# Cross-layer units reordered and the repeated field rows loaded in 8 KB runs: a CIN tower on one core

## Chip, core and metric

The kernel runs on one core of a Trainium2 chip. The metric is the device time of one execution in microseconds (us), as the median of several runs; smaller is better.

## What is computed

For each of 512 samples 32 embedding rows of 16 numbers are looked up, and a "compressed interaction network" of three layers is run over them. Each layer multiplies every one of the 32 fields with every channel of the layer before, sums the products with a weight matrix, adds a bias and clips at zero. Of layers 0 and 1 the first 64 channels are kept and the last 64 go on to the next layer; of layer 2 all 128 are kept. The kept channels are summed over the 16 embedding positions and go through a small dense network of three layers.

```python
z = (x0[:, :, None, :] * h[:, None, :, :]).reshape(B, F * G, E)
y = relu(einsum('oc,bce->boe', Ws[i], z) + bs[i][None, :, None])
x_keep, h = (y[:, :half, :], y[:, half:, :])     # last layer: both are y
...
z = concatenate([sum over E of all x_keep, dense_ctx], axis=1)
h = maximum(z @ W_top1 + b_top1, 0)
h = maximum(h @ W_top2 + b_top2, 0)
y = h @ W_top3
```

## The kernel before

The batch is cut into 16 chunks of 32 samples, that is 512 columns (samples times 16 positions). All data is float32. The work of a chunk `c` is layer 0, then layer (1, c), then layer (2, c). The engines run these in the order layer (1, c), layer 0 of chunk c + 1, layer (2, c), then layer (1, c + 1), and so on; each engine has its own fixed program and waits on semaphores.

**A cross layer** (1 or 2) has 32 x 64 = 2048 products per column, in 16 tiles of 128 partitions, two tiles to a unit, so 8 units. A tile holds field 2j times the 64 channels of `h` in partitions 0 to 63 and field 2j + 1 times the same channels in partitions 64 to 127. The fields come from `xrep`, which holds each field's row repeated on 64 partitions; `h` lies in PSUM. `make_unit` (L351) has VectorE multiply one unit (128 x 1024) in one instruction, L345.

**Kinds of units.** `KINDS` (L32) gives each of the 8 units a kind. A "P" unit (plain) goes to TensorE as float32: four passes over 512 columns (L476). An "S" or "D" unit is split: ScalarE rounds it to float32r as `z_high` (`make_high`, L549), and product minus `z_high` is `z_low`. TensorE then runs six cheaper passes, four with `z_high` (L453, L455) and two with `z_low` (L466). For an "S" unit GpSimd makes `z_low` (L296) from a copy in SBUF (`z_whole`, a ring of 3). For a "D" unit VectorE makes it (L370) from a copy in PSUM (`z_psum`, a ring of 2), two units after the multiplication (`LAG`). In the last chunk's layer 2 the D units are S units. TensorE takes the units in order, the low part of a split unit three units later (`LOW_LAG`), and what is left behind the last unit.

**Around it.** ScalarE empties the PSUM sum of each layer: for layers 0 and 1 two writes of `h` and one of `kept` (`evacuate`, L546). In its layer (2, c) program the evacuation of layer 0 of chunk c + 1 stands behind the second split unit (`j == 1`, L612); in layer (1, c) that of layer (2, c - 1) stands there. VectorE can start layer (2, c) only when `h` of layer 1 is there, which needs the end of TensorE's layer (1, c). Between the cross layers VectorE makes `rest_whole` (L329, layer 0's products of fields that are 16 apart) and two layer-0 units (L338), and sums two kept tiles (L390, L396). GpSimd's program is: the lows of layer (1, c), the low part of `rest_whole` (L287), eight indirect gathers for chunk c + 2 (L280), the lows of layer (2, c).

**Loads.** SyncE issues, per chunk and in one queue: `store_x0`, which writes the gathered rows to a DRAM buffer once the gathers have landed (L224), `load_rot` (L238 to L241), which reads them back in rotated order for layer 0 and waits for VectorE's layer 0 of the chunk before, and `load_xrep`, four transfers of 1 MB in two parts of 8 tiles, each part in two halves of 64 partitions. Each part has a semaphore; `make_layer` waits for it at units 0 and 4 of layer 1. `load_xrep(c)` waits until VectorE has multiplied layer (2, c - 2). Below, T stands for the start of VectorE's first multiplication of a layer (2, c).

Of the kernel before, what the change touches and what calls it, by code (L numbers as in the profile page):

```python
# [12 lines left out]
P = 128  # L13
FIELDS = 32
EMB = 16
HALF = 64
COLS = 512
# [7 lines left out]
CROSS_TILES = FIELDS * HALF // P  # L25
UNIT = 2
UNITS = CROSS_TILES // UNIT
# [1 line left out]

KINDS = "PSDSDSPP"  # L32
SPLIT_UNITS = [k for k in range(UNITS) if KINDS[k] != "P"]
PLAIN_UNITS = [k for k in range(UNITS) if KINDS[k] == "P"]
SPLITS = len(SPLIT_UNITS)
# [5 lines left out]
SPLIT_RING = 5  # L41
LAG = 2
LOW_LAG = 3
XREP_PARTS = 2


def kind_of(layer, c, k, chunks):

    if layer == 2 and c == chunks - 1 and KINDS[k] == "D":
        return "S"  # L50
    return KINDS[k]


def cin_tower(nc, ids, table, w0a, w0b, w0_rest, w1, w2, biases, dense,
# [10 lines left out]
    x0_dram = nc.dram_tensor("x0_rows", (chunks, ROWS, COLS), F32, kind="Internal").ap()  # L65
# [30 lines left out]
    with ExitStack() as ctx:  # L96
# [15 lines left out]
        xrep = sb("xrep", [P, 2, CROSS_TILES, COLS])  # L112
# [94 lines left out]
        def _(sp):  # L207
# [37 lines left out]
            def load_xrep(c):  # L245
                u = c % 2
                if c >= 2:
                    sp.wait_ge(plain_made, plains_to[2, c - 2])
                    sp.wait_ge(split_made, splits_to[2, c - 2])
                per = CROSS_TILES // XREP_PARTS  # L250
                for q in range(XREP_PARTS):
                    for half in range(2):
                        win = x0_dram[c][2 * per * q + half:2 * per * q + half + 1, :]
                        src = bass.AP(tensor=win.tensor, offset=win.offset,
                                      ap=[[0, HALF], [2 * COLS, per], [1, COLS]])
                        sp.dma_start(xrep[HALF * half:HALF * (half + 1), u, per * q:per * (q + 1), :],
                                     src).then_inc(xrep_loaded[u][q], 16)

            for c in range(chunks):
                store_x0(c)  # L260
# [367 lines left out]
def _laid_out(inputs):  # L628

    import numpy as np  # L630

    f = {k: np.asarray(v) for k, v in inputs.items()}
    a = {}
    tables = [f[f"tbl_{i}"] for i in range(FIELDS)]
    starts = np.cumsum([0] + [t.shape[0] for t in tables[:-1]])
    batch = f["ids"].shape[0]
    chunks = batch // SAMPLES


    rows = f["ids"].T.reshape(FIELDS, chunks, QUARTER, LOOKUPS).transpose(0, 2, 1, 3).reshape(P, -1)  # L640
    offsets = np.repeat(starts.astype(rows.dtype), QUARTER * LOOKUPS).reshape(P, LOOKUPS)
    a["ids"] = np.concatenate([rows, offsets], axis=1)
    a["table"] = np.concatenate(tables, axis=0)


    w0 = f["L0_rec_W0"].reshape(P, FIELDS, FIELDS)
    g, k, t = np.meshgrid(np.arange(FIELDS), np.arange(QUARTER), np.arange(PAIR_TILES), indexing="ij")
    other = (g + PAIR_TILES * k + t) % FIELDS
    a["w0a"] = w0[:, g, other].reshape(P, P, PAIR_TILES).transpose(1, 2, 0)
    w0b = w0[:, other, g]  # L650
    w0b[:, :, 0, 0] = 0
    a["w0b"] = w0b.reshape(P, P, PAIR_TILES).transpose(1, 2, 0)

    g = np.arange(FIELDS)
    a["w0_rest"] = w0[:, g, (g + FIELDS // 2) % FIELDS].T
    for i in (1, 2):

        w = f[f"L0_rec_W{i}"].reshape(P, UNITS, UNIT, P).transpose(3, 1, 2, 0)
        a[f"w{i}"] = w[:, PLAIN_UNITS + SPLIT_UNITS]
    a["biases"] = np.stack([f[f"L0_rec_b{i}"] for i in range(3)], axis=1)  # L660
    a["dense"] = f["dense_ctx"].T
    a["top1"] = f["W_top1"]
    a["top1_bias"] = f["b_top1"].reshape(-1, P).T
    a["top2"] = f["W_top2"].reshape(-1, P, f["W_top2"].shape[1]).transpose(1, 0, 2)
    a["top2_bias"] = f["b_top2"].reshape(-1, P).T
    a["top3"] = f["W_top3"].reshape(-1, P).T
    return {k: np.ascontiguousarray(v) for k, v in a.items()}
# [16 lines left out]
```

## Time and profile before

| | us |
|---|---|
| median of 3 runs (lowest, highest) | 556.98 (556.0, 557.79) |
| the profiled execution | 557.7 |
| its span in the trace | 555.9 |
| TensorE busy in the span | 490.7 (88%) |
| VectorE busy | 448.5 (81%) |
| GpSimd busy | 394.1 (71%) |
| ScalarE busy | 271.7 (49%) |
| mean granted TensorE clock | 0.96 |

The span goes from the first instruction to the last; the 1.8 us between it and the execution's own time lie around it. Engines: PE is TensorE's matmul, PEld its weight load, DVE VectorE, ACT ScalarE, POOL GpSimd, SPq the queue of SyncE. A name such as L345 is a line of the kernel before. In a row of the timeline the first number is the start, the second the duration, both in us, and square brackets hold the idle time of the engine before it and what ended it.

### The profile page before, as it was taken

To read this page: it belongs to the slowest core of one execution; us is meant where nothing else is said; L and a number is where in the kernel's file an instruction comes from. 1 tells how busy PE (TensorE), PEld (TensorE's weight loads), DVE (VectorE), ACT (ScalarE), POOL (GpSimd) and SP (SyncE) were. 2 spreads that over 40 slices of the span, in tenths; PEclk is the share of its full clock that TensorE was granted. 3 is DMA by queue.
4 is the path that set the end of the run, shared out by engine and by line. 5 is a ranking of instruction groups with operands and counts; after the bars stand their busy time and mean duration, and the time that the engine had idled before them with its cause. 6 is when DMAs were issued, how large, how long until landed. Compare 5 with 4: busy or idle time off the path is not lost.

```text
span 555.9 us, 4672 instructions
## 1 busy us (share of the span) xinstructions
PE 490.7 (88%) x1540; PEld 299.1 (54%) x1540; DVE 448.5 (81%) x411; ACT 271.7 (49%) x338; POOL 394.1 (71%) x247
## 2 busy tenths in 40 slices
PE   0247898998989898989989898989999898989998
PEld 0124564655656565646556565656565565656463
DVE  2337898989898998979797988979797989988520
ACT  3133646446464556465554636564564545464412
POOL 6714878678886878678778868787787878645440
PEclk9978999899989998999989899999999898999799
DMA  6797969796989979696969789696969698892000
GB/s 206 177 212 198 209 170 203 177 218 141 235 160 224 188 186 207 175 210 170 211 145 229 149 215 196 178 205 169 204 164 220 127 232 180 213 197 75 1 0 0
DMA packets 51898, 96.98 MB, mean 174 GB/s; under 512 B 5409, under 2 KB 10753, under 8 KB 51874
## 3 DMA queue, kind: packets, MB, share of 16 engines
q1 hardware_dynamic: 47778, 95.62, 77.4%
q0 software_dynamic: 4096, 1.06, 1.5%
q8 instruction: 12, 0.20, 0.2%
q14 instruction: 12, 0.10, 0.1%
HBM read 95.09 MB, written 1.57 MB: 174 GB/s over the span
## 4 chain that ended last, share of the span: by engine, by line
PE 66%; DVE 10%; ACT 8%; issue 7%; DMA 5%; POOL 1%; SPq 1%
PE y L476 25%; PE y L466 14%; PE y L453 12%; PE y L455 11%; DMA xrep<-x_rows 4%; ACT h L546 4%; DVE z_psum L345 3%; DVE z_plain L345 3%; DVE z_whole L345 3%; ACT z_high L549 3%; ACT kept L546 2%; POOL gathered L280 1%; PE h L534 1%; PE z_psum L510 1%; PE z_psum L503 1%
## 5 line engine op out<-in xcount | busy, mean ns | idle before, releaser
L296 POOL TENSOR_TENSOR z_low<-z_whole,z_high 128x1024 fp32r<-128x1024 f32 x98 | 232.5, 2395 | 81.1 <-ACT z_high L549 80.9
L476 PE MATMUL y<-z_plain,w_plain 128*128 128x512 f32 x384 | 182.2, 597 | 7.0 <-DVE z_plain L345 7.0
L453 PE MATMUL y<-z_high,w_high 128*128 128x512 f32 x320 | 145.9, 456 | 30.3 <-ACT z_high L549 30.3
L345 DVE TENSOR_TENSOR z_plain<-xrep,h 128x1024 f32<-128x1024 f32 x96 | 115.0, 1211 | 51.9 <-ACT h L546 43.2
L549 ACT ACTIVATE z_high<-z_whole 128x1024 fp32r<-128x1024 f32 x98 | 103.1, 1052 | 104.4 <-DVE z_whole L345 104.2
L280 POOL DMA_INDIRECT gathered<-table,idx x128 | 125.5, 980 | 36.9 <-issue 36.6
L455 PE MATMUL y<-z_high,w_low 128*128 128x512 f32 x320 | 132.4, 414 | 0.0
L466 PE MATMUL y<-z_low,w_high 128*128 128x512 f32 x320 | 123.5, 484 | 0.0
L345 DVE TENSOR_TENSOR z_whole<-xrep,h 128x1024 f32<-128x1024 f32 x98 | 118.4, 1210 | 2.4 <-POOL z_low L296 2.4
L476 PEld LDWEIGHTS y<-z_plain,w_plain 128*128 128x128 f32 x384 | 73.0, 190 | 65.8 <-issue 58.3
L453 PEld LDWEIGHTS y<-z_high,w_high 128*128 128x128 f32 x320 | 64.0, 200 | 61.9 <-ACT z_high L549 42.7
L466 PEld LDWEIGHTS y<-z_low,w_high 128*128 128x128 f32 x320 | 62.9, 197 | 39.6 <-issue 29.7
L439 PE MATMUL y<-z_plain,w_sb 128*128 128x512 f32 x128 | 59.3, 607 | 24.9 <-DVE z_plain L338 24.9
L345 DVE TENSOR_TENSOR z_psum<-xrep,h 128x1024 f32<-128x1024 f32 x62 | 75.8, 1222 | 5.7 <-DMA xrep<-x_rows 5.7
L370 DVE TENSOR_TENSOR z_low<-z_psum,z_high 128x1024 fp32r<-128x1024 f32 x62 | 75.4, 1216 | 0.8 <-ACT z_high L549 0.2
L455 PEld LDWEIGHTS y<-z_high,w_low 128*128 128x128 f32 x320 | 64.1, 200 | 18.3 <-issue 6.6
L546 ACT ACTIVATE h<-y,bias_sb 64x512 f32<-64x512 f32 x64 | 41.7, 652 | 62.5 <-PE y L466 52.9
L549 ACT ACTIVATE z_high<-z_psum 128x1024 fp32r<-128x1024 f32 x62 | 63.2, 1020 | 7.3 <-DVE z_psum L345 4.7
L549 ACT ACTIVATE rest_parts<-rest_whole 32x512 fp32r<-32x512 f32 x48 | 30.2, 629 | 56.4 <-DVE rest_whole L329 55.6
L439 PEld LDWEIGHTS y<-z_plain,w_sb 128*128 128x128 f32 x128 | 24.8, 195 | 50.3 <-issue 48.4
L287 POOL TENSOR_TENSOR rest_parts<-rest_whole,rest_parts 32x512 fp32r<-32x512 f32 x16 | 35.4, 2211 | 19.3 <-ACT rest_parts L549 19.3
L546 ACT ACTIVATE kept<-y,bias_sb 64x512 f32<-64x512 f32 (+1 forms) x48 | 32.8, 683 | 32.4 <-PE y L466 31.6
(30 smaller groups left out, 150.4 us busy)
## 6 DMA issues: line engine op xcount, KB each, us to landing
xrep<-x_rows SPq DMA_DIRECT2D x64, 1024.0 KB, 18.2
rot<-x_rows SPq DMA_DIRECT2D x32, 512.0 KB, 5.7
rot<-x_rows SPq DMA_DIRECT2D x16, 256.0 KB, 3.1
gathered<-table,idx POOLq DMA_INDIRECT x128, 8.5
rest_rot<-x_rows SPq DMA_DIRECT2D x16, 128.0 KB, 2.1
z_whole<-w SPq DMA_DIRECT2D x2, 640.0 KB, 5.8
x_rows<-gathered SPq DMA_DIRECT2D x16, 64.0 KB, 1.5
xrep<-top SPq DMA_DIRECT2D x2, 512.0 KB, 4.1
```

Of the source, the lines that this page charges most:

```text
L280: nc.gpsimd.indirect_dma_start(out=gathered[:, u, q * EMB:(q + 1) * EMB], out_offset=None, in_=table, in_offset=bass.IndirectOffsetOnAxis( ...
L287: nc.gpsimd.tensor_tensor(out=rest_parts[0:FIELDS, :], in0=rest_whole[:], in1=rest_parts[0:FIELDS, :].bitcast(F32), op=ALU.subtract).then_ ...
L296: nc.gpsimd.tensor_tensor(out=z_low[:, no % SPLIT_RING, :, :], in0=z_whole[:, whole_no[layer, c, k] % WHOLE_RING, :, :], in1=z_high[:, no ...
L345: return nc.vector.tensor_tensor(out=to, in0=xrep[:, c % 2, UNIT * k:UNIT * (k + 1), :], in1=h[layer - 1][:].unsqueeze(1).to_broadcast([P, ...
L370: nc.vector.tensor_tensor(out=z_low[:, no % SPLIT_RING, :, :], in0=z_psum[:, psum_no[layer, c, k] % PSUM_RING, :, :], in1=z_high[:, no % S ...
L439: last = nc.tensor.matmul(acc[:], w0_sb[:, UNIT * k + t, :], z_plain[:, no % PLAIN_RING, t, :], start=k + t == 0, stop=False)
L453: nc.tensor.matmul(y_of(layer, c)[:], w_high[layer][:, j, t, :], z_high[:, no % SPLIT_RING, t, :], start=False, stop=False)
L455: nc.tensor.matmul(y_of(layer, c)[:], w_low[layer][:, j, t, :], z_high[:, no % SPLIT_RING, t, :], start=False, stop=False)
L466: last = nc.tensor.matmul(y_of(layer, c)[:], w_high[layer][:, j, t, :], z_low[:, no % SPLIT_RING, t, :], start=False, stop=end and t == UN ...
L476: last = nc.tensor.matmul(y_of(layer, c)[:], w_plain[layer][:, j, t, :], z_plain[:, no % PLAIN_RING, t, :], start=k + t == 0, stop=False)
L546: return nc.scalar.activation(dst, src, ACT.Relu, bias=bias)
L549: return nc.scalar.activation(dst, src, ACT.Copy)
```

## The change

Two things. First, `KINDS` becomes `"PSPSDSDP"`: units 0, 2, 7 are plain, 1, 3, 5 are GpSimd's (S), 4 and 6 are VectorE's (D). Before, 0, 6, 7 were plain, 1, 3, 5 were S, and 2 and 4 were D. There are as many units of each kind as before. Second, tile j now pairs field j (partitions 0 to 63) with field 16 + j (64 to 127), so the rows that one partition wants lie next to each other in DRAM: `load_xrep` reads four rows as one run of 8 KB instead of single rows of 2 KB, in four parts of 4 tiles with a semaphore each. The host lays out the weights of layers 1 and 2 to match.

```diff
-KINDS = "PSDSDSPP"
+KINDS = "PSPSDSDP"
...
-XREP_PARTS = 2
+XREP_PARTS = 4
...
                 per = CROSS_TILES // XREP_PARTS
                 for q in range(XREP_PARTS):
                     for half in range(2):
-                        win = x0_dram[c][2 * per * q + half:2 * per * q + half + 1, :]
-                        src = bass.AP(tensor=win.tensor, offset=win.offset,
-                                      ap=[[0, HALF], [2 * COLS, per], [1, COLS]])
-                        sp.dma_start(xrep[HALF * half:HALF * (half + 1), u, per * q:per * (q + 1), :],
-                                     src).then_inc(xrep_loaded[u][q], 16)
+                        row = CROSS_TILES * half + per * q
+                        win = x0_dram[c][row:row + 1, :]
+                        src = bass.AP(tensor=win.tensor, offset=win.offset, ap=[[0, HALF], [1, per * COLS]])
+                        dst = xrep[HALF * half:HALF * (half + 1), u, per * q:per * (q + 1), :]
+                        sp.dma_start(dst.rearrange("p j n -> p (j n)"), src).then_inc(xrep_loaded[u][q], 16)
...
-        w = f[f"L0_rec_W{i}"].reshape(P, UNITS, UNIT, P).transpose(3, 1, 2, 0)
+        w = f[f"L0_rec_W{i}"].reshape(P, 2, CROSS_TILES, HALF).transpose(1, 3, 2, 0).reshape(P, UNITS, UNIT, P)
         a[f"w{i}"] = w[:, PLAIN_UNITS + SPLIT_UNITS]
```

VectorE, layer (2, 0), with what each instruction waits for. `z_plain` is a P unit, `z_whole` an S unit, `z_psum` a D unit. Before:

```order
L345 TENSOR_TENSOR z_plain<-xrep,h 128x1024 [waits plain_used,h1_ready]
L345 TENSOR_TENSOR z_whole<-xrep,h 128x1024 [waits low_made_pool]
L345 TENSOR_TENSOR z_psum<-xrep,h 128x1024 [waits low_made_dve]
L345 TENSOR_TENSOR z_whole<-xrep,h 128x1024 [waits low_made_pool]
L345 TENSOR_TENSOR z_psum<-xrep,h 128x1024 [waits low_made_dve]
L370 TENSOR_TENSOR z_low<-z_psum,z_high 128x1024 [waits high_made]
L345 TENSOR_TENSOR z_whole<-xrep,h 128x1024 [waits low_made_pool]
L345 TENSOR_TENSOR z_plain<-xrep,h 128x1024 [waits plain_used]
L370 TENSOR_TENSOR z_low<-z_psum,z_high 128x1024 [waits high_made]
L345 TENSOR_TENSOR z_plain<-xrep,h 128x1024 [waits plain_used]
```

The same place of the changed kernel, whose lines stand two further down:

```order
L347 TENSOR_TENSOR z_plain<-xrep,h 128x1024 [waits plain_used,h1_ready]
L347 TENSOR_TENSOR z_whole<-xrep,h 128x1024 [waits low_made_pool]
L347 TENSOR_TENSOR z_plain<-xrep,h 128x1024 [waits plain_used]
L347 TENSOR_TENSOR z_whole<-xrep,h 128x1024 [waits low_made_pool]
L347 TENSOR_TENSOR z_psum<-xrep,h 128x1024 [waits low_made_dve]
L347 TENSOR_TENSOR z_whole<-xrep,h 128x1024 [waits low_made_pool]
L347 TENSOR_TENSOR z_psum<-xrep,h 128x1024 [waits low_made_dve]
L372 TENSOR_TENSOR z_low<-z_psum,z_high 128x1024 [waits high_made]
L347 TENSOR_TENSOR z_plain<-xrep,h 128x1024 [waits plain_used]
L372 TENSOR_TENSOR z_low<-z_psum,z_high 128x1024 [waits high_made]
```

A plain unit has moved from seventh to third place, both D units have moved two units later, and the layer now ends with a low part.

ScalarE at the start of layer (2, 0), where the two writes of `h` and the one of `kept` empty layer 0 of chunk 1. Before:

```order
L549 ACTIVATE z_high<-z_whole 128x1024
L549 ACTIVATE z_high<-z_psum 128x1024
L546 ACTIVATE h<-y,bias_sb 64x512 x2
L546 ACTIVATE kept<-y,bias_sb 64x512
L549 ACTIVATE z_high<-z_whole 128x1024
L549 ACTIVATE z_high<-z_psum 128x1024
```

And of the changed kernel:

```order
L551 ACTIVATE z_high<-z_whole 128x1024 x2
L548 ACTIVATE h<-y,bias_sb 64x512 x2
L548 ACTIVATE kept<-y,bias_sb 64x512
L551 ACTIVATE z_high<-z_psum 128x1024
L551 ACTIVATE z_high<-z_whole 128x1024
L551 ACTIVATE z_high<-z_psum 128x1024
```

The evacuation still stands behind the second split unit, but that is now unit 3 instead of unit 2.

SyncE's issues for chunk 0 and the first of chunk 1. Before:

```order
L224 DMA x_rows<-gathered 128x128
L225 DMA x_rows<-gathered 64x128
L238 DMA rest_rot<-x_rows 32x2x512
L239 DMA rot<-x_rows 128x1x512
L241 DMA rot<-x_rows 128x1x1024 x2
L256 DMA xrep<-x_rows 64x8x512 x4
```

And of the changed kernel:

```order
L224 DMA x_rows<-gathered 128x128
L225 DMA x_rows<-gathered 64x128
L238 DMA rest_rot<-x_rows 32x2x512
L239 DMA rot<-x_rows 128x1x512
L241 DMA rot<-x_rows 128x1x1024 x2
L259 DMA xrep<-x_rows 64x2048 x8
```

The order is the same; four transfers of 64 x 8 rows of 2 KB have become eight of 64 rows of 8 KB.

## Rows read from the trace of the kernel before

**Rows 1.** Stretches: busy us of PE, PEld, DVE, ACT, POOL (instructions); PEclk, DMA share, GB/s.

```profile
58.90:88.73 29.83, 28.06 (x94) 17.36 (x93) 27.07 (x26) 16.44 (x21) 24.18 (x17) 1.00 0.88 189
88.73:120.14 31.41, 29.64 (x94) 18.56 (x93) 28.19 (x26) 16.33 (x21) 23.71 (x15) 0.95 0.93 197
...
sum 459.75, PE 433.01 PEld 269.63 DVE 414.42 ACT 243.81 POOL 352.28; mean PE 28.87 PEld 17.98 DVE 27.63 ACT 16.25 POOL 23.49
```

**Rows 2.** Who waited for whom: us in total, times, longest.

```profile
PE y L453 <- ACT z_high L549: 30.3, 17, 3.2
DVE z_psum L345 <- DMA xrep<-x_rows: 5.7, 3, 4.5
```

**Rows 3.** Timeline, TensorE, the resumption after its idle time, here and one period earlier.

```profile
250.13 0.50 PE L453 MATMUL y<-z_high,w_high 128*128 128x512 f32 x1 [1.77 <-ACT z_high L549]
252.08 0.62 PE L466 MATMUL y<-z_low,w_high 128*128 128x512 f32 x2
...
279.93 0.50 PE L453 MATMUL y<-z_high,w_high 128*128 128x512 f32 x1 [1.77 <-ACT z_high L549]
```

**Rows 4.** Timeline, ScalarE, layer (2, c) that starts at T = 272.31: evacuation, next `z_high`.

```profile
276.89 1.33 ACT L546 ACTIVATE h<-y,bias_sb 64x512 f32<-64x512 f32 x2
...
278.83 1.04 ACT L549 ACTIVATE z_high<-z_whole 128x1024 fp32r<-128x1024 f32 x1
```

**Rows 5.** Timeline, VectorE: rest of the period T = 242.51, start of T = 272.31.

```profile
242.51 1.22 DVE L345 TENSOR_TENSOR z_plain<-xrep,h 128x1024 f32<-128x1024 f32 x1 [2.89 <-ACT h L546]
...
265.15 0.82 DVE L329 TENSOR_TENSOR rest_whole<-rest_rot 32x512 f32<-32x512 f32 x1
...
272.31 1.22 DVE L345 TENSOR_TENSOR z_plain<-xrep,h 128x1024 f32<-128x1024 f32 x1 [2.89 <-ACT h L546]
273.45 1.21 DVE L345 TENSOR_TENSOR z_whole<-xrep,h 128x1024 f32<-128x1024 f32 x1
```

**Rows 6.** Timeline, ScalarE and VectorE: `h` for layer (1, 0), that layer, layer 0, first T.

```profile
30.56 1.33 ACT L546 ACTIVATE h<-y,bias_sb 64x512 f32<-64x512 f32 x2 [8.37 <-PE y L445]
...
36.19 1.22 DVE L345 TENSOR_TENSOR z_plain<-xrep,h 128x1024 f32<-128x1024 f32 x1 [8.70 <-DMA xrep<-x_rows]
...
45.32 1.23 DVE L345 TENSOR_TENSOR z_psum<-xrep,h 128x1024 f32<-128x1024 f32 x1 [4.52 <-DMA xrep<-x_rows]
...
54.45 1.81 DVE L338 TENSOR_TENSOR z_plain<-rot 128x1024 f32<-128x1024 f32 x1 [0.42 <-DMA rot<-x_rows]
58.90 1.22 DVE L345 TENSOR_TENSOR z_plain<-xrep,h 128x1024 f32<-128x1024 f32 x1 [2.64 <-ACT h L546]
```

**Rows 7.** Chain of work that ended last: one plain unit on TensorE.

```profile
285.47 1.72 PE y L476 x4
```

**Rows 8.** Timeline, GpSimd: first gather of two chunks, and the lows behind.

```profile
239.72 0.96 POOL L280 DMA_INDIRECT gathered<-table,idx  x1 [0.16 <-issue]
...
249.44 7.08 POOL L296 TENSOR_TENSOR z_low<-z_whole,z_high 128x1024 fp32r<-128x1024 f32 x3
...
269.52 0.96 POOL L280 DMA_INDIRECT gathered<-table,idx  x1 [0.16 <-issue]
```

**Rows 9.** Stretches: `rot` loading, `xrep` loading, the end of `xrep`'s load.

```profile
262.00:264.00 2.00, 2.00 (x11) 1.64 (x10) 2.00 (x2) 0.93 (x1) 2.00 (x2) 1.00 1.01 366
276.00:284.00 8.00, 6.22 (x21) 4.45 (x20) 8.00 (x8) 5.66 (x7) 7.37 (x6) 0.81 1.07 199
284.00:285.00 1.00, 1.00 (x5) 0.81 (x4) 1.00 (x2) 0.00 (x0) 1.00 (x1) 0.80 0.52 106
```

**Rows 10.** Timeline, TensorE in layer (1, 0), behind the wait for the second part.

```profile
47.66 0.50 PE L453 MATMUL y<-z_high,w_high 128*128 128x512 f32 x1 [3.18 <-ACT z_high L549]
```

**Rows 11.** Timeline, SyncE's queue: the stores behind the gathers, two chunks.

```profile
256.05 0.34 SPq L224 DMA_DIRECT2D x_rows<-gathered  x1
...
286.36 0.34 SPq L224 DMA_DIRECT2D x_rows<-gathered  x1
```

**Rows 12.** Page, DMA issues: count and median us to landing.

```profile
gathered<-table,idx POOLq DMA_INDIRECT x128, 8.5
```

## Prediction

> **What bounds the kernel now.** I read the stretches from one T to the next first. There are 15 periods in 459.75 us, 30.65 on average, and in them TensorE is busy 433.0, VectorE 414.4, GpSimd 352.3 [rows 1]. So TensorE is nearest to the bound, with about 1.8 us idle per period. Periods come in two lengths: 7 of about 29.8 with the granted clock at 1.00, and 8 of about 31.4 with a mean of 0.95, in which TensorE is busy 1.6 longer for the same 94 matmul records [rows 1]. In the short ones TensorE runs at 2.4 GHz throughout; in the long ones it falls to 1.2 GHz for a while.
>
> The list of waits says where TensorE stands: 30.3 us in 17 waits of L453 for `z_high` [rows 2]. In a period it is one wait of 1.77 [rows 3], early in layer (2, c): the four `z_high` passes (H below) of units 1 and 2 are through, and ScalarE makes unit 3's `z_high` only behind the evacuation of layer 0, 1.94 long (276.89 to 278.83) [rows 4]. In the long period the clock falls soon after this wait. VectorE too waits, 2.89 before T, for `h` [rows 5], but that is TensorE's length of layer (1, c) seen from VectorE: it has that much to spare. The rest is a start, T of chunk 0 at 58.90 [rows 6], and a tail of 37 us behind the last T, 518.65 (58.90 + 459.75).
>
> I follow the period that starts at T = 272.31, and then price the start.
>
> **1. The wait for `z_high` in layer (2, c).** VectorE's instructions start 1.13 to 1.14 apart [rows 5]. After the change the evacuation stands behind unit 3. VectorE starts that unit at 272.31 + 3 x 1.13 = 275.70 and ends 1.21 later; ScalarE's `z_high` takes 1.04 more and ends at 278.0, the evacuation until 279.95, unit 4's `z_high` until 281.0, TensorE at 281.05. TensorE was idle from 279.93 - 1.77 = 278.16; it now has plain unit 2 between the two H, 1.72 [rows 7], so it is idle from 279.88. The wait is 1.17 instead of 1.77: **minus 0.60 a period**, and a clean period is 29.8 - 0.6 = 29.2.
>
> **2. GpSimd, who was just in time.** The first low part is wanted by TensorE behind unit 4's H, before and after. Before it was read at 252.08, and GpSimd had it at 249.44 + 7.08 / 3 = 251.80 [rows 3, 8]. GpSimd's chain does not shrink with the period: from T to `rest_whole` 265.15 - 242.51 = 22.64 [rows 5], plus 0.4 since VectorE's last low of the layer now waits for unit 6's `z_high` (three behind the evacuation, 0.93 apart: 282.9, against a turn at 272.31 + 9 x 1.13 = 282.5); from there to the first gather 269.52 - 265.15 = 4.37; gathers 249.44 - 239.72 = 9.72; one low 2.36 [rows 5, 8]. Sum 39.5, so it is ready at 39.55 - p in the next period of length p. TensorE wants it at 281.05 plus one H, 1.0 (252.08 - 250.13 is two, 0.24 a pass) [rows 3]: T + 9.75. It waits 29.8 - p, so p = 29.2 + 29.8 - p, **p = 29.5** on average. The next two lows come 2.36 apart and TensorE reaches them 2.4 and more apart, so they add nothing. Fourteen periods have gathers ahead: 14 x 29.5 + 29.2 = 442.2, against 459.75: minus 17.5 if the clock holds.
>
> **3. The clock.** A wait of 1.77 was followed by half clock in 8 of 15 periods. With 1.17 alone I expect none; but in some periods GpSimd's wait stands 1 us behind it, up to 0.8 more. I take one fall in 15, 1.6 us [rows 1]. Steady part: **minus 15.9**. Bounds: none falls, minus 17.5; all 8 stay, minus 4.7.
>
> **4. The end of a layer.** The D low of unit 6 is now VectorE's last of the layer and TensorE's too. VectorE has it at 282.9 + 1.2 = 284.1; TensorE needs it at about 287.4, four us later. In layer (1, c) VectorE is further ahead still. Cost nil; if the cover of 3 us were gone, each us would cost 1 us in each of 31 layers. VectorE gains no instruction: 20 multiplications and lows per period as before. In the last layer all splits are GpSimd's and TensorE comes to it late, behind the dense work: nil.
>
> **5. The loads.** Are 8 KB runs faster? While `rot` loads, in runs up to 4 KB into 128 partitions, the queue moves 366 GB/s; while `xrep` loads, in 2 KB runs into 64 partitions at a time, 199 [rows 9]. Both differences could be the cause, so the price has two ends: nothing, or nearly twice the rate. I take nothing, since both transfers of a part still go into 64 partitions one after the other, and the DMA share is full at either rate.
>
> The Trainium skill, page "SBUF — State Buffer", section "Door 1: The DMA port swizzle", says that a transfer into partitions 0 to 63 reaches 8 of the 16 ports, some 218 GB/s at most however long it is. By that rule the run length buys nothing, and the trace's 199 agrees with it.
>
> In the steady part the load is hidden either way: VectorE's three waits of a `z_psum` unit for `xrep` are 5.7 us, 4.5 of them in the start [rows 2]. SyncE issues 8 instead of 4, still behind the same two waits, with the transfer queued behind itself; nil.
>
> **6. The start.** Here the load binds. Part 0 of `xrep(0)` lands at 36.19, part 1 at 45.32 [rows 6], so 4.6 a quarter: 31.6, 36.2, 40.8, 45.3. VectorE has `h` at 30.56 + 1.33 = 31.9 [rows 6]. Now the last quarter leaves it two multiplications, two lows and P7, at 45.3 unit 6, 46.5, 47.6, 48.7 to 49.9, instead of 45.32 + 6 x 1.13 = 52.1. From 47.66 [rows 10] to 57.4 (`h` takes 1.5 before T) TensorE took 9.7 for two H, two plain units and five lows (0.96, 1.72, 0.48 each), 7.8, and a wait of 0.4; the other 1.5 is half clock. Now it has one H, one plain unit and four lows from there, 4.6, plus the same 1.5: 53.8, T = 55.3. VectorE's layer 0 waits for `rot(1)`, 54.45 before; that store queues behind `xrep(0)` and comes no later, so it is done by 55.7 at most. **Minus 3.5**, bounds 0 (if `rot(1)` slips) and 10 (next part).
>
> **Sum.** 557.7 - 15.9 - 3.5 = 538.3 for the profiled execution; the median of before is 0.7 lower: **537.6 us**. Tail unchanged.
>
> **Rivals.**
>
> *Loads twice as fast.* For it: 366 against 199. `xrep(0)` is then in by about 36, VectorE runs from 32.0 in one go to 43.3, TensorE ends near 47.5, T at 49: 6.5 more. **531.** Against: 64 partitions stay.
>
> *The clock falls as often as before.* The two waits together reach 2.0 us in some periods, more than 1.77. Seven more falls, 11.2: **549.** Against: the wait that precedes every fall in this trace is 1.77, and on average it becomes 1.5.
>
> *The gathers are held until `xrep` has loaded.* A gather takes 8.5 to land in the median [rows 12], with `xrep` in flight. If longer runs ahead of it hold it until the load ends, the loop store, `rot`, `xrep`, gathers landed, store closes on itself: from the store at 256.05 to the end of the load, about 284.6 [rows 9, 11], 28.6, plus the 1.7 from there to the next store, 286.36: 30.3 a period, and `rot(1)` slips at the start. 557.0 - 14 x 0.35 - 1.4 is about **551**.
>
> The Trainium skill, page "DMA: Bandwidth & Descriptors", section "Queues, rings and completion order", says that an engine drains a whole packet of one ring before it turns to the next; that speaks against this change, and no row here shows runs of 8 KB.
>
> *Slower: the gathers land well behind the load.* Same loop, but the last gather needs more after the load's end, since they were all held. Each us costs 14. With 3.3 us instead of 1.7 a period is 31.9: 14 x (31.9 - 30.65) = plus 17, **573**; it is slower than before from 2.3 us on (period 30.9, with the gain of the start gone too).
>
> *No change.* A wait of the old length returns elsewhere, say on the low of unit 6: **556.**
>
> **Chances.** Forecast 0.50, faster loads 0.11, clock 0.11, held gathers 0.10, no change 0.06, slower 0.12. A measurement of this kernel tells 0.3%, 1.7 us, from nothing. The range 529 to 552 takes in the first four, and the bounds of steps 3 and 6. Faster: 0.82, same 0.06, slower 0.12.
>
> **What would show it.** Step 1: TensorE's wait (now L455) for `z_high` about 1.2 in layer (2, c). Step 2: small waits of L468 for GpSimd's `z_low`, periods near 29.5. Step 3: PEclk at 1.00 in nearly all periods. Step 5: `xrep` stretches near 200 GB/s. Step 6: first T near 55.5. Wrong if the periods stay above 30.3, or if VectorE waits for `rot` or `xrep` in the steady part.

## The result, and the profile after

The changed kernel takes **539.52 us** (median of 4 runs, 535.46 to 547.71) against 556.74 of the kernel before (4 runs beside it, 556.0 to 557.79). The ratio is **0.9665**, 95% interval 0.9606 to 0.9724. The interval leaves out the run of 547.71, in which TensorE's granted clock was 0.975, lower than in the other three (0.984 to 0.994). The profiled execution is the one of 535.46, with a span of 533.6.

The table splits both spans at T, the start of layer (2, c) on VectorE, as the prediction did.

| us | before | after | difference | predicted |
|---|---|---|---|---|
| first T | 58.90 | 55.20 | -3.70 | -3.5 |
| 15 periods | 459.75 | 444.57 | -15.18 | -15.9 |
| behind the last T | 37.25 | 33.83 | -3.42 | 0 |
| span | 555.9 | 533.6 | -22.3 | -19.4 |

Stretches from T to T, the columns of [rows 1]:

```profile
55.20:84.72 29.52, 29.38 (x93) 18.20 (x94) 27.91 (x26) 15.56 (x20) 24.06 (x15) 0.94 0.90 214
...
202.96:232.58 29.62, 28.36 (x94) 17.29 (x93) 26.95 (x25) 16.23 (x21) 24.12 (x16) 1.00 0.81 192
232.58:262.07 29.49, 28.32 (x94) 17.28 (x93) 26.95 (x26) 16.23 (x21) 24.04 (x15) 1.00 0.82 196
262.07:291.95 29.88, 28.40 (x94) 17.28 (x93) 27.11 (x26) 16.23 (x21) 24.41 (x17) 1.00 0.86 202
291.95:322.43 30.48, 29.31 (x97) 17.72 (x96) 26.98 (x25) 16.91 (x21) 24.54 (x16) 1.00 0.77 179
...
sum 444.57, PE 425.56 PEld 260.13 DVE 403.12 ACT 240.94 POOL 350.91; mean PE 28.37 PEld 17.34 DVE 26.87 ACT 16.06 POOL 23.39
```

No period behind the first has a clock below 1.00, where 8 of 15 had a mean of 0.95 before. TensorE's busy time falls by 7.4 (433.0 to 425.6) and its idle time within the periods from 26.7 (459.75 - 433.01) to 19.0.

The list of waits, which answers to [rows 2]:

```profile
PE y L455 <- ACT z_high L551: 19.6, 18, 2.2
DVE z_plain L340 <- DMA rot<-x_rows: 18.8, 13, 3.1
PEld y L468 <- POOL z_low L298: 8.2, 22, 1.0
DVE z_psum L347 <- DMA xrep<-x_rows: 4.4, 2, 2.2
```

The timeline of TensorE at T = 262.07, which answers to [rows 3]:

```profile
270.79 0.50 PE L455 MATMUL y<-z_high,w_high 128*128 128x512 f32 x1 [1.17 <-ACT z_high L551]
...
272.29 0.74 PE L468 MATMUL y<-z_low,w_high 128*128 128x512 f32 x2 [0.30 <-POOL z_low L298]
```

The wait for `z_high` is 1.17, and 1.5 us behind it stands a new one for GpSimd's first low, 0.30 here and at most 0.55 in this execution. In the page `xrep` now lands in 14.5 us for 512 KB, and a gather still needs 8.6, as in [rows 12]:

```profile
xrep<-x_rows SPq DMA_DIRECT2D x128, 512.0 KB, 14.5
...
gathered<-table,idx POOLq DMA_INDIRECT x128, 8.6
```

VectorE at the start, which answers to [rows 6]: a wait per quarter, and T behind the second half of `rot(1)`, not behind `h`.

```profile
39.48 1.23 DVE L347 TENSOR_TENSOR z_psum<-xrep,h 128x1024 f32<-128x1024 f32 x1 [2.25 <-DMA xrep<-x_rows]
...
43.99 1.23 DVE L347 TENSOR_TENSOR z_psum<-xrep,h 128x1024 f32<-128x1024 f32 x1 [2.16 <-DMA xrep<-x_rows]
...
54.06 1.23 DVE L340 TENSOR_TENSOR z_plain<-rot 128x1024 f32<-128x1024 f32 x1 [3.14 <-DMA rot<-x_rows]
55.20 1.21 DVE L347 TENSOR_TENSOR z_plain<-xrep,h 128x1024 f32<-128x1024 f32 x1
```

TensorE before and at the first T, where layer (1, 0) ends and layer 0's second product is waited for; its granted clock from 56 to 58 is 0.51:

```profile
49.78 1.32 PE L468 MATMUL y<-z_low,w_high 128*128 128x512 f32 x5
...
55.34 3.13 PE L441 MATMUL y<-z_plain,w_sb 128*128 128x512 f32 x4 [2.38 <-DVE z_plain L340]
```

The wait that the prediction had not seen in the steady part is the one for `rot`: 18.8 us in 13. The question to the experiments was therefore which of two things sets the periods now: GpSimd's row of gathers and lows, as step 2 says, or the loads.

### The profile page after: what moved, and what is told of

Its sections match the earlier page's. It is cut to its first block, busy times and chain, and to the rows that moved or that the text cites. A ratio compares the mean times of both kernels' runs of the same rounds, so it can differ in the third digit from the quotient of the medians.

```text
span 533.6 us, 4766 instructions
## 1 busy us (share of the span) xinstructions
PE 479.3 (90%) x1540; PEld 287.5 (54%) x1540; DVE 436.7 (82%) x411; ACT 269.6 (51%) x338; POOL 392.4 (74%) x247
## 2 busy tenths in 40 slices
DMA packets 28346, 96.98 MB, mean 182 GB/s; under 512 B 6433, under 2 KB 11777, under 8 KB 20130
## 4 chain that ended last, share of the span: by engine, by line
PE 30%; DVE 23%; POOL 16%; DMA 13%; issue 11%; ACT 5%; SPq 1%; DVEq 0%
POOL gathered L282 12%; PE y L478 10%; DVE z_whole L347 7%; PE y L468 7%; DVE z_plain L347 6%; PE y L455 5%; DMA gathered<-table,idx 5%; DVE z_low L372 5%; PE y L457 5%; DMA rot<-x_rows 5%; DMA x_rows<-gathered 3%; DVE z_psum L347 3%; POOL rest_parts L289 2%; POOL z_low L298 2%; ACT h L548 2%
## 5 line engine op out<-in xcount | busy, mean ns | idle before, releaser
L455 PE MATMUL y<-z_high,w_high 128*128 128x512 f32 x320 | 151.8, 474 | 19.7 <-ACT z_high L551 19.6
L282 POOL DMA_INDIRECT gathered<-table,idx x128 | 129.7, 1013 | 36.9 <-issue 36.6
L457 PE MATMUL y<-z_high,w_low 128*128 128x512 f32 x320 | 126.2, 394 | 0.0
L468 PE MATMUL y<-z_low,w_high 128*128 128x512 f32 x320 | 104.3, 440 | 1.8 <-POOL z_low L298 1.7
L455 PEld LDWEIGHTS y<-z_high,w_high 128*128 128x128 f32 x320 | 60.4, 189 | 55.3 <-ACT z_high L551 35.6
L441 PE MATMUL y<-z_plain,w_sb 128*128 128x512 f32 x128 | 61.4, 623 | 26.8 <-DVE z_plain L340 26.8
L468 PEld LDWEIGHTS y<-z_low,w_high 128*128 128x128 f32 x320 | 58.7, 189 | 33.0 <-issue 15.3
L457 PEld LDWEIGHTS y<-z_high,w_low 128*128 128x128 f32 x320 | 60.7, 190 | 23.7 <-issue 11.9
L340 DVE TENSOR_TENSOR z_plain<-rot 128x1024 f32<-128x1024 f32 x32 | 40.8, 1283 | 19.0 <-DMA rot<-x_rows 18.8
L289 POOL TENSOR_TENSOR rest_parts<-rest_whole,rest_parts 32x512 fp32r<-32x512 f32 x16 | 30.3, 1892 | 34.1 <-ACT rest_parts L551 34.1
## 6 DMA issues: line engine op xcount, KB each, us to landing
xrep<-x_rows SPq DMA_DIRECT2D x128, 512.0 KB, 14.5
```

The lines of the kernel that those rows point to most:

```text
L282: nc.gpsimd.indirect_dma_start(out=gathered[:, u, q * EMB:(q + 1) * EMB], out_offset=None, in_=table, in_offset=bass.IndirectOffsetOnAxis( ...
L289: nc.gpsimd.tensor_tensor(out=rest_parts[0:FIELDS, :], in0=rest_whole[:], in1=rest_parts[0:FIELDS, :].bitcast(F32), op=ALU.subtract).then_ ...
L441: last = nc.tensor.matmul(acc[:], w0_sb[:, UNIT * k + t, :], z_plain[:, no % PLAIN_RING, t, :], start=k + t == 0, stop=False)
L455: nc.tensor.matmul(y_of(layer, c)[:], w_high[layer][:, j, t, :], z_high[:, no % SPLIT_RING, t, :], start=False, stop=False)
L457: nc.tensor.matmul(y_of(layer, c)[:], w_low[layer][:, j, t, :], z_high[:, no % SPLIT_RING, t, :], start=False, stop=False)
L468: last = nc.tensor.matmul(y_of(layer, c)[:], w_high[layer][:, j, t, :], z_low[:, no % SPLIT_RING, t, :], start=False, stop=end and t == UN ...
```

## The experiments

Diffs are against the changed kernel. In each block the median stands first, then the ratio to the kernel before, run beside it on the same chip. "Sum" is the 15 periods of the profiled execution.

### Halves of the change

**The order alone**, with the loads of before:

```diff
-XREP_PARTS = 4
+XREP_PARTS = 2
...
-                        row = CROSS_TILES * half + per * q
-                        win = x0_dram[c][row:row + 1, :]
-                        src = bass.AP(tensor=win.tensor, offset=win.offset, ap=[[0, HALF], [1, per * COLS]])
+                        win = x0_dram[c][2 * per * q + half:2 * per * q + half + 1, :]
+                        src = bass.AP(tensor=win.tensor, offset=win.offset,
+                                      ap=[[0, HALF], [2 * COLS, per], [1, COLS]])
...
-        w = f[f"L0_rec_W{i}"].reshape(P, 2, CROSS_TILES, HALF).transpose(1, 3, 2, 0).reshape(P, UNITS, UNIT, P)
+        w = f[f"L0_rec_W{i}"].reshape(P, UNITS, UNIT, P).transpose(3, 1, 2, 0)
```

> Only the new order of the units; fields still paired (2j, 2j + 1), loads as before in 2 parts with 2 KB runs. Theory (the order gives the steady gain, the loads only the start): TensorE's wait for z_high in layer (2, c) is 1.17 us instead of 1.77 and the periods are near 29.6, so 15 us of the 17 stay; the start keeps its wait for the second part, first T about 57 to 58. 540 to 543 us. Rival (the 8 KB runs carry the gain by freeing the DMA queue): the periods stay near 30.3 or more, 550 us or more.

Measured 544.66, 0.9828 (0.9758 to 0.9898), just above the 540 to 543 expected. First T 59.46, sum 448.15, which is 5.9 above the 442.2 of step 2. One period has a fall of the clock (31.75), and VectorE waits 17.9 us in 14 for `rot`; how much is owed to which, this run does not tell.

**The loads alone**: `KINDS = "PSDSDSPP"`.

> Only the new loads (8 KB runs, four parts, fields j and 16 + j); the units in the old order. Theory: the periods stay at 29.8 and 31.4 with waits of 1.77 for z_high and falls of the clock; the start is 3 to 4 us shorter. 551 to 554 us. Rival (the loads carry the gain): 545 us or less, periods below 30.2.

Measured 552.68, 0.9935 (0.9905 to 0.9964). First T 56.19, sum 460.17, periods of 29.8 and 31.4 as before, TensorE's wait for `z_high` 30.5 in 18. The loads give the start and nothing in the periods; the order gives the periods and nothing at the start. The two gains alone, 11.44 and 3.42, come to 14.9, and both changes together gave 18.5 in the same set; the 3.6 between them are less than the spread of the runs of one kernel (5.6 for the changed one) and are not explained.

**Four parts in 2 KB runs**: `XREP_PARTS` stays 4, the source pattern is that of before.

> New order and four parts with a semaphore each, but fields paired (2j, 2j + 1) as before, so runs of 2 KB. Theory (run length buys nothing or a few per cent, the parts buy the start): within 2 us of the changed kernel, 538 to 542, first T near 55 to 56. Rival (long runs matter): xrep loads at 199 GB/s as before, VectorE waits longer for rot, 543 us or more.

Measured 538.46, 0.9693 (0.9655 to 0.9731). First T 55.25, sum 445.84. Stretches of this kernel at the start, then of the changed one, while `xrep(0)` loads:

```profile
32.00:36.00 4.00, 2.52 (x6) 1.16 (x7) 2.58 (x3) 1.68 (x2) 0.54 (x1) 1.00 1.06 228
36.00:40.00 4.00, 3.41 (x10) 1.54 (x9) 2.07 (x2) 1.06 (x1) 2.61 (x2) 1.00 1.07 230
```

```profile
32.00:36.00 4.00, 2.60 (x7) 1.24 (x8) 3.33 (x3) 1.59 (x2) 0.62 (x1) 1.00 1.03 229
36.00:40.00 4.00, 3.47 (x11) 1.54 (x9) 1.75 (x3) 1.06 (x1) 3.35 (x2) 1.00 1.02 227
```

The last figure is GB/s: the same at 2 and at 8 KB. The run length buys nothing; what helps the start is the number of parts.

**The changed kernel again**, on this chip:

> The changed kernel once more, as a measure of its spread beside the others. 536 to 541 us; the runs differ by how often the clock falls.

Measured 537.58, 0.9667 (0.9612 to 0.9723); its runs lie between 534.99 at a clock of 0.997 and 540.63 at 0.984. The profiled one (540.63) has two periods of 31.7. Stretches, and TensorE's timeline in the first of the two:

```profile
231.53:260.78 29.25, 28.07 (x94) 17.42 (x93) 26.86 (x25) 16.23 (x21) 23.70 (x15) 1.00 0.83 211
260.78:292.45 31.67, 29.82 (x94) 18.48 (x93) 26.86 (x25) 16.33 (x21) 26.26 (x18) 0.95 0.83 198
```

```profile
269.50 0.50 PE L455 MATMUL y<-z_high,w_high 128*128 128x512 f32 x1 [1.17 <-ACT z_high L551]
...
271.38 1.22 PE L468 MATMUL y<-z_low,w_high 128*128 128x512 f32 x2 [0.68 <-POOL z_low L298]
272.41 0.63 PE L455 MATMUL y<-z_high,w_high 128*128 128x512 f32 x1
```

Behind 1.17 and 0.68 a pass takes 0.63 instead of 0.39: the clock is at 1.2 GHz. The second such period has 1.17 and 0.70. But two other periods of the same execution have 1.17 and 0.75, and 1.17 and 0.70, and the clock does not fall there (30.28 and 30.25 long). So the stacked pair makes a fall possible and does not settle it.

### Is it the loads?

**`xrep` into 128 partitions at a time**, one transfer per part; partition p of tile j then holds field (p // 4 + j) mod 32, and the weights and VectorE's wait are changed to match:

```diff
-                    for half in range(2):
-                        row = CROSS_TILES * half + per * q
-                        win = x0_dram[c][row:row + 1, :]
-                        src = bass.AP(tensor=win.tensor, offset=win.offset, ap=[[0, HALF], [1, per * COLS]])
-                        dst = xrep[HALF * half:HALF * (half + 1), u, per * q:per * (q + 1), :]
+                    win = x0_dram[c][per * q:per * q + 1, :]
+                    src = bass.AP(tensor=win.tensor, offset=win.offset,
+                                  ap=[[COLS, FIELDS], [0, QUARTER], [1, per * COLS]])
+                    dst = xrep[:, u, per * q:per * (q + 1), :]
...
```

> The changed kernel with xrep loaded in one transfer of 1 MB into all 128 partitions per part instead of two into 64: partition p of tile j holds field (p // 4 + j) mod 32, the weights laid out to match, runs still 8 KB. Theory (the 64 partitions cap the rate, not the run length): xrep's load at 350 GB/s or more, first T near 49, VectorE's waits for rot in the steady part gone, periods 29.2 to 29.9: 527 to 531 us. Rival (the rate is capped by the reading of rows by many partitions or by the queue): 200 to 230 GB/s, 536 to 541 us.

Measured 537.3, 0.9646 (0.9572 to 0.972): no better than the change. Stretches at the start, at the beginning of the steady part, and the landing times:

```profile
28.00:30.00 2.00, 1.28 (x4) 0.38 (x2) 0.00 (x0) 0.66 (x2) 0.00 (x0) 1.00 1.00 422
...
46.18:80.71 34.53, 31.09 (x94) 19.29 (x93) 26.96 (x26) 16.32 (x21) 27.53 (x19) 0.90 0.65 243
...
80.71:109.89 29.18, 28.00 (x94) 17.44 (x93) 26.86 (x25) 16.23 (x21) 22.45 (x14) 1.00 0.55 199
109.89:140.17 30.28, 28.38 (x94) 17.29 (x93) 26.86 (x26) 16.24 (x21) 25.19 (x17) 1.00 0.54 192
```

```profile
xrep<-x_rows SPq DMA_DIRECT2D x64, 1024.0 KB, 11.2
...
gathered<-table,idx POOLq DMA_INDIRECT x128, 2.4
```

The load is nearly twice as fast, 422 GB/s, T comes 9.0 us earlier (46.18), and no wait for `rot` is left in the steady part. Yet the periods are 29.2 and 30.3 by turns, a mean of 29.73, where the changed kernel has 29.68 in the periods with gathers ahead. So **the waits for `rot` do not set the periods**; they stood where VectorE would else have waited for `h`. The 9.0 us went into the first period (34.53, 5.0 more than in the changed kernel) and into two falls of the clock (31.7, together 2.9); two falls stand in the second set's profile of the changed kernel too, so these are not the load's for certain. In the first period:

```profile
55.95 11.70 POOL L297 TENSOR_TENSOR z_low<-z_whole,z_high 128x1024 fp32r<-128x1024 f32 x5
```

```profile
58.36 1.22 PE L467 MATMUL y<-z_low,w_high 128*128 128x512 f32 x2 [2.27 <-POOL z_low L297]
59.38 0.63 PE L454 MATMUL y<-z_high,w_high 128*128 128x512 f32 x1
```

GpSimd ends its eight gathers only at 55.95, 9.8 after T (5.6 in the next period, 8.2 and 7.1 by turns in most later ones), and TensorE waits 2.27 and then runs at half clock.

**The same in 2 KB runs**, 16 transfers of 256 KB:

> As the one with 128 partitions, but one transfer of 256 KB per tile, so runs of 2 KB. Theory (run length buys little): still above 330 GB/s, first T 49 to 51, 528 to 533 us. Rival (long runs matter): back to about 200 to 250 GB/s and 536 us or more.

Measured 536.66, 0.9617 (0.9544 to 0.9691), the load at 386 to 389 GB/s, first T 46.99, sum 453.07. The width counts and the run length hardly: 422 against 388 at 128 partitions, and nothing at 64.

### Is it GpSimd's row?

**Half of the gathers** from chunk 2 on: `for q in range(LOOKUPS // 2)`, and SyncE's wait to match. This kernel leaves out half of the look-ups, and so computes something else.

> The changed kernel with only 4 of the 8 gathers per chunk from chunk 2 on; the other rows keep what an earlier chunk left there. Theory (GpSimd's chain, rest_whole to gathers to first low, sets part of the period, and the gathers' landing sets when rot comes): no wait of L468 for GpSimd, no wait for rot, every period 29.2 or 29.3, sum of the 15 near 438 instead of 444.6: 530 to 533 us. Rival (GpSimd and the loads have slack): no change, 536 to 541.

Measured 529.73, 0.9513 (0.9439 to 0.9587), sum 438.12, every period behind the first at 29.18 to 29.23, and no wait of TensorE for GpSimd. It is what a clean period was predicted to be, 29.2.

**All the gathers, in three places**, where GpSimd stands idle. `gathers(c, first, last)` issues the look-ups from `first` up to, but not including, `last` of chunk c:

```diff
             for c in range(chunks):
+                early = 2 if c else 7
+                gathers(c + 2, 0, early)
                 make_lows(1, c)
+                gathers(c + 2, early, early + 1)
                 if c + 1 < chunks:
                     make_rest_low(c + 1)
-                if c + 2 < chunks:
-                    for q in range(LOOKUPS):
-                        gather(c + 2, q)
+                gathers(c + 2, early + 1, LOOKUPS)
                 make_lows(2, c)
```

> The changed kernel with GpSimd's gathers for chunk c + 2 issued in three places, two ahead of its lows of layer (1,c) and one behind them, where it stands idle (2.9 and 2.1 us in the spread kernel's rows), and only five behind rest_low; in chunk 0, where it idles 9 us, seven ahead, one behind. All eight are done, so the computation is whole. Theory (the eight gathers in a row hold the first low of layer (2,c), as the run with half the gathers gave 438.1 us for the 15 periods): periods 29.2 to 29.4, their sum 438 to 440, no wait of TensorE for GpSimd over 0.3 us, time 529 to 533. Rival (DMA: it was the halved traffic of rows that helped, or VectorE's waits for rot set the periods): sum 443 to 447 as with the change, time 535 to 540. Rival (the early gathers push layer 1's lows late): TensorE waits for z_low in layer 1, time 540 or more.

Measured **530.28**, 0.9526 (0.9497 to 0.9555), four runs within 0.65 us. Stretches and waits:

```profile
200.91:230.11 29.20, 28.03 (x94) 17.44 (x93) 26.86 (x26) 16.23 (x21) 24.46 (x16) 1.00 0.83 204
...
sum 438.51, PE 420.64 PEld 261.45 DVE 400.06 ACT 240.94 POOL 348.97; mean PE 28.04 PEld 17.43 DVE 26.67 ACT 16.06 POOL 23.26
```

```profile
PE y L460 <- ACT z_high L556: 20.5, 19, 2.0
DVE z_plain L345 <- DMA rot<-x_rows: 7.6, 5, 2.4
```

GpSimd is as busy as before (349.0 against 350.9), but it is in time, and the two are told apart: not how much it does, but what stands ahead of the first low. No wait of TensorE for GpSimd is left, and in the 15 periods the wait of 1.17 alone was never followed by a fall of the clock.

**The later evacuation**: in ScalarE's loop of layer 2 `if j == 1` becomes `if j == 2`, so that the third pair no longer waits behind it.

> The changed kernel with layer 0's evacuation in layer (2, c) behind ScalarE's third split unit instead of the second. Theory (two bounds lie almost together): TensorE's wait for z_high there shrinks from 1.17, but it then waits that much longer for GpSimd's first low part (wanted at T + 8.6 instead of T + 9.75, ready at 39.55 minus the period), so periods stay near 29.5: 536 to 540 us. Rival (GpSimd has slack, the wait for z_high is all): about 1.1 us less per period, 520 to 524 us.

Measured 539.98, 0.9688 (0.9606 to 0.9769), sum 447.31. The waits:

```profile
PE y L468 <- POOL z_low L298: 17.4, 11, 2.2
```

The wait for `z_high` shrinks to 4.1 in 5, and the one for GpSimd takes its place, longer (0.9 to 2.2) and with three falls. ScalarE's delay was the cover of GpSimd's.

### Both cures

> xrep loaded to 128 partitions at a time (one transfer per part, 8 KB runs) and the gathers in three places as in the run before it. Theory: the spread load starts the first period at 46.2 us and no later wait for rot is left, and the gathers' new places take away what the first period (34.5 us, TensorE 2.3 us for z_low behind eight gathers and then at half clock) gave back: first period 29.2 to 29.6, sum 438 to 441, time 519 to 525. Rival (what the first period loses is the clock alone, for another reason): first period 33 to 35, time 527 to 532. Rival (a quicker start is always given back): 535 to 538.

Measured **523.38**, 0.9403 (0.9372 to 0.9434); sum 438.01, all periods 29.2. This time the quicker load is kept. Of the 7.0 between the spans of this kernel and the one with the gathers in three places alone (521.5 and 528.5) 4.8 are the earlier first T (49.65 against 54.45) and 0.5 the periods. The other 1.7 stand behind the last T, where the clock fell in the one execution and not in the other. The first T, though, is at 49.65, not 46.2.

> The run before it with the evacuation of layer 0 behind the third split unit of layer 2 rather than behind the second, so that TensorE's third pair of high products does not wait for ScalarE. Theory (after GpSimd's chain is out of the way the wait of 1.17 us for z_high is the bound, and it goes): the wait for GpSimd that appeared when this was tried alone (17.4 us) does not come back in full; periods 28.0 to 28.8, sum 421 to 432, time 503 to 516. Rival (GpSimd's lows are still just behind: 5 gathers, rest_low and six lows are 27 us of a period of 28): TensorE waits for z_low 0.5 to 1 us a period, periods 29, time 518 to 523. Rival (the evacuation a unit later makes h late, and VectorE starts layer (1,c+1) late): VectorE's wait for h up by 1 us, no gain.

Measured **520.19**, 0.9328 (0.9293 to 0.9364); sum 435.15, periods 29.0. The theory asked for 28.0 to 28.8 and fell: the wait moved on by one unit, 0.95 in front of the fourth `z_high`, 1.17 - 0.95 = 0.2 gained a period. The rival with periods of 29 and 518 to 523 us has the numbers right, but not the wait: none of TensorE for `z_low` stands there.

The last run asks for the 3.4 us of the first T:

```diff
-                early = 2 if c else 7
+                early = 2
```

> The kernel with the spread load, the gathers in three places and the later evacuation, except that in chunk 0 too only two gathers, not seven, stand ahead of GpSimd's lows of layer (1,0). Theory (seven gathers at 25 to 35 us lie beside layer 0 of chunk 0, its h comes 2.3 us later and the clock falls behind it: first period start 49.7 instead of 46.2): the first period starts at 46.3 to 47.5, the five gathers behind rest_low end at about 53 and TensorE waits for z_low under 0.5 us, so the first period is 29.0 to 30, sum 435 to 436, time 516 to 518.5. Rival (the start was late for another reason, such as the spread of the clock): start 49 to 50, time 520 as before. Rival (five gathers behind rest_low still hold the first low, as eight did): first period over 31, time 518.5 to 521.

Measured 522.06 (517.14 to 524.74), 0.9344 (0.9291 to 0.9398): with the run before it within the uncertainty. First T 50.62, first period 29.00. So five gathers are few enough in the first period too, and the theory on the start fell. The timeline of VectorE, GpSimd and TensorE at the start, and a stretch behind it:

```profile
25.17 1.76 DVE L344 TENSOR_TENSOR z_plain<-rot 128x1024 f32<-128x1024 f32 x1 [0.44 <-DMA rot<-x_rows]
...
26.01 1.76 POOL L281 DMA_INDIRECT gathered<-table,idx  x1 [0.16 <-issue]
...
24.88 6.12 PE L445 MATMUL y<-z_plain,w_sb 128*128 128x512 f32 x8 [24.88 <-DVE z_plain L344]
```

```profile
32.00:36.00 4.00, 2.00 (x3) 0.99 (x4) 3.36 (x3) 2.27 (x3) 0.00 (x0) 0.65 0.62 231
```

In the spread kernel without early gathers TensorE started layer 0 at 23.98, 0.9 sooner, since `rot` had landed sooner, before any early gather was issued. TensorE's eight passes took 5.08 there and take 6.12 here, and the clock was 1.00 at 32 to 36, not 0.65. The 0.9 and the 1.04 are the 2.0 by which `h` is later; the rest is the clock. The early gathers are not shown to cause it, and two things speak against them. In the kernel with 64-partition loads and seven early gathers in the same place `h` is ready at 31.2, no later than in the changed kernel (31.8), and its clock is at 1.00 from 32 to 36. And in kernels without any early gather the eight passes took 5.07 to 6.29. Why the spread kernels with early gathers start 3.5 to 4.4 late stays open.

## Why the prediction was right, and where not

It said 537.6 us, 19.4 less than its profiled execution of before. Measured were 539.5 and 537.6 in two sets, 17.2 and 18.5 less than before beside them; the profiled executions differ by 22.3.

**Step 1, the wait for `z_high`**: right. 1.17 as worked out, and clean periods of 29.18 to 29.23, behind the first, in the kernels with half the gathers and with the gathers in three places, against 29.2.

**Step 2, GpSimd**: right in mechanism, and nearly in size. One chain, from T to the first low of the next layer (2, c):

```profile
232.58 1.22 DVE L347 TENSOR_TENSOR z_plain<-xrep,h 128x1024 f32<-128x1024 f32 x1 [0.99 <-ACT h L548]
...
241.28 1.22 DVE L372 TENSOR_TENSOR z_low<-z_psum,z_high 128x1024 fp32r<-128x1024 f32 x1 [0.69 <-ACT z_high L551]
...
256.00 0.67 DVE L331 TENSOR_TENSOR rest_whole<-rest_rot 32x512 f32<-32x512 f32 x1
```

```profile
259.10 1.98 POOL L282 DMA_INDIRECT gathered<-table,idx  x1 [0.16 <-issue]
...
269.85 7.10 POOL L298 TENSOR_TENSOR z_low<-z_whole,z_high 128x1024 fp32r<-128x1024 f32 x3
```

It is 269.85 + 7.10 / 3 - 232.58 = 39.6 long; over 13 periods it is 39.0 to 39.8, and 39.5 was predicted. The parts moved against each other: VectorE's is 23.42, not 23.04, since its low waits 0.69 for `z_high` and not 0.4, while the first gather comes 3.1 behind `rest_whole` instead of 4.37 and the row of gathers takes 10.7 instead of 9.72. The 13 periods behind the first that have gathers ahead average 29.68 (385.84 / 13), against 29.5, with waits for `z_low` where they were expected. The chain is the binding one, as the run with half the gathers and the one with all of them in three places show: 438.1 and 438.5, where 15 clean periods of 29.2 are 438.0.

**Step 3, the clock**: one fall was taken and the profiled execution has one, but by luck: it is in the first period and stands behind TensorE's wait of 2.38 for layer 0's product at 55.34, not behind the two waits that the step counted. The second set's execution has two, both behind these, so the number varies from run to run and with it the time, by about 1.5 us a fall (31.7 against 30.3 for a long period without one). The rival "the clock falls as often" was right that the two waits together, 1.17 and 0.7, can bring a fall, but not that it would come to 8.

**Step 4**: right; no wait of TensorE stands at the D low of unit 6.

**Step 5, the loads**: right that runs of 8 KB buy nothing. **What failed is the sentence "in the steady part the load is hidden either way"** as far as it covers `rot`. The prediction looked at `xrep` alone there, and set as a mark of its being wrong that VectorE waits for `rot`. It did, 18.8 us in 13 waits, one of them the 30.48 period:

```profile
320.07 1.25 DVE L340 TENSOR_TENSOR z_plain<-rot 128x1024 f32<-128x1024 f32 x1 [2.56 <-DMA rot<-x_rows]
```

VectorE goes from there to T at 322.43 with no wait for `h`. Other such waits, such as 1.21 in the period before T = 262.07, are followed by a wait for `h` still. The price is small. In the period of 30.48 the next one is 29.21, since GpSimd's low is then in time; TensorE, behind the late T, waits 0.19 for VectorE, 0.17 for `z_high` and then 1.39 instead of 1.17, 0.6 in all. And the spread kernel, without a wait for `rot`, has 29.73 a period where it does not fall, no less than the 29.68 here. So most of the 444.57 - 442.2 = 2.4 by which the sum is over the prediction is not the price of `rot`; where it comes from is not resolved. Order alone, in 2 parts, has the same waits (17.9 in 14), so they are not the new loads' doing. That they come from the shorter period, with a loop of gather, store and load that did not shrink, is argued only; they shrink to 7.6 in 5 where the gathers are in three places.

On the rate the trace agrees with the Trainium skill, page "SBUF — State Buffer", section "Door 1: The DMA port swizzle": the page gives about 218 GB/s for 64 partitions and 436 for 128. In the stretches here that hold loads into 64 partitions the core moved 199 to 233 GB/s at either run length, all its transfers counted, and in those into 128 it moved 386 to 430.

**Step 6, the start**: the number is right, 55.20 against 55.3, but not the path that it was summed along, so that is luck. The sum had TensorE end layer (1, 0) at 53.8 and `h` set T. TensorE ended it at 51.1 (49.78 + 1.32), and `h` was there at 52.5 (ScalarE's two writes start at 51.20 and take 1.33). What T waited for was `rot(1)`, whose product started only at 54.06; the prediction had it as a bound, 55.7. That the parts shorten the start, and not the run length, is shown by the kernel with 2 KB runs, 55.25.

**Tail unchanged**: -3.4 in the profiled execution, but this is the execution and not the change. The two rows of dense work (L503 and L510 before, L505 and L512 after) took 4.46 and 5.93 in the chain before, where the clock was at 0.63 and 0.69, and 3.62 and 3.42 now, at 1.00. In the second set's execution of the same kernel they take 3.95 and 6.44, and 37.2 us lie behind its last T, as before:

```profile
500.18 3.95 PE z_psum L505 x8
504.13 6.44 PE z_psum L512 x8
```

It is not step 3's cause either: before, TensorE was busy without a gap from 505 on when the clock fell near 520. What makes the clock fall there stays open. So the 3.4 in the 22.3 between the profiled executions are not owed to the change, and the medians, 17.2 and 18.5 apart, are the fairer measure.

**The held gathers** (551 and 573) did not come: gathers land in 8.6 as before. By the rule of the Trainium skill, page "DMA: Bandwidth & Descriptors", section "Queues, rings and completion order", longer packets should have held them longer. The packets did become longer (28346 instead of 51898 for the same 96.98 MB); the median moved by 0.1.

## What to carry to other kernels

When a wait goes, the next one is often an engine that was just in time, and its own row (here 9.7 us of gathers issued ahead of the first low) has to be shortened at the place where it is awaited, not in its total: moving three issues into idle gaps was worth 7 to 9 us, as much as halving their number. A faster load and a later evacuation were each worth nothing until that was done, and 7 and 3 us behind it, about 5 of the 7 by the earlier first T. So a cure that shows nothing alone is tried again behind the one that removes the binding wait, before it is dropped.

## What the runs showed of the hardware

- A gather beside loads into 64 partitions lands in 6.2 to 8.6 us in the median of a kernel (8.5 before, 8.6 after, 6.2 with the loads alone), and in 2.4 or 2.5 beside the same bytes into 128 partitions. The DMA share of the periods, the first and the last aside, is 0.77 to 0.89 in the changed kernel and 0.51 to 0.57 in the spread one, for about the same GB/s (179 to 209, and 184 to 199).
- TensorE's clock can fall behind short waits, but none of these settles it. A wait of 1.77 alone was followed by 1.2 GHz in 8 of 15 periods. A wait of 1.17 with one of 0.63 to 0.77 behind it was followed by it in 8 of 22 periods (2 of 4 in the changed kernel's second profile, 1 of 3 with the order alone, 0 of 3 with four parts in 2 KB runs, 2 of 6 and 3 of 6 in the two spread ones); with a smaller one behind it (0.18 to 0.55), once in 12. With 1.17 alone, never in the kernels with half the gathers and with the gathers in three places.
- A product of two operands in SBUF on VectorE (layer 0's) and GpSimd's work hold each other up. The gather at 259.10, shown at step 2, takes 1.98 where a gather takes 0.95 elsewhere. It starts beside this product, which takes its usual 1.23:

```profile
259.02 1.23 DVE L340 TENSOR_TENSOR z_plain<-rot 128x1024 f32<-128x1024 f32 x1 [1.21 <-DMA rot<-x_rows]
```

In the last run the product at 25.17 takes 1.76 and starts while GpSimd still makes the low of `rest_whole`, which starts at 23.62 and takes 2.23. In the spread kernel, where such a low and a product overlap for 0.3 us only, they take 1.41 and 1.25. The products with `h`, which is in PSUM, stay at 1.21 beside the same gathers. The Trainium skill, page "SBUF — State Buffer", section "🔬 SBUF: two separate sides", calls this an exclusive lock of a port pair that VectorE and GpSimd share: whichever starts first has it for the whole instruction, and a VectorE operation with two SBUF inputs takes it only against a GpSimd operation that reads SBUF. The trace agrees: the gather, whose indices (`idx`) lie in SBUF, ends 0.8 behind the end of the product (261.08 and 260.25).
